# Half of the heads of each exponential tile added by an accumulating DMA on GpSimd's queue

## The edit

In the first three groups GpSimd issues, for each of key tiles 1 to 3, one DMA that reads heads 2 and 3 of the key tile and adds them to heads 2 and 3 of tile 0 in SBUF (128 partitions x 2 heads x 512 fp32, 512 KB), and then adds heads 0 and 1 itself with two instructions in place of four. The DMA of a key tile is issued after the DMA of the one before has landed. ScalarE waits for the DMA too before it overwrites a key tile, and TensorE before the row sums. The last group is as before.

```diff
+BY_DMA = 2
@@ semaphores
+        probs_added_dma = [sem(f"probs_added_dma_{kt}") for kt in range(1, NT)]
@@ row_sums, TensorE
                 if group < GROUPS * B - 1:
+                    pe.wait_ge(probs_added_dma[NT - 2], LDMA * (group + 1))
                     sum_buffer(n, g, 0, True, True)
@@ exp_tiles, ScalarE
                         act.wait_ge(probs_added, (NT - 1) * (group - 1) + kt + 1)
+                        act.wait_ge(probs_added_dma[kt], LDMA * group)
@@ add_to_first, GpSimd
-                for h4 in range(GH):
+                by_dma = BY_DMA if group < GROUPS * B - 1 else 0
+                if by_dma:
+                    heads = slice(GH - by_dma, GH)
+                    if kt > 1:
+                        pool.wait_ge(probs_added_dma[kt - 2], LDMA * (group + 1))
+                    pool.dma_start(probs[:, first, heads], probs[:, other, heads], accum_op=ALU.add
+                                   ).then_inc(probs_added_dma[kt - 1], LDMA)
+                for h4 in range(GH - by_dma):
                     last = pool.tensor_tensor(probs[:, first, h4], probs[:, first, h4], probs[:, other, h4], ALU.add)
                 last.then_inc(probs_added, 1)
```

## The computation

```python
def reference(x, adj, ...):        # x 16 x 512 x 256, adj 16 x 512 x 512
    x = _layernorm(x + _L0_gnn_ref(x, L0_gnn_W, L0_gnn_a, adj), axis=-1)
    x = _layernorm(x + _L1_gnn_ref(x, adj, Wq, Wk, Wv, Wg, bg), axis=-1)
    return x

def _L1_gnn_ref(x, adj, Wq, Wk, Wv, Wg, bg):
    NH, DK = 8, 32
    q, k, v = ((x @ W.T).reshape(b, n, NH, DK) for W in (Wq, Wk, Wv))
    scores = jnp.einsum('bqhd,bkhd->bhqk', q, k) / jnp.sqrt(jnp.float32(DK))
    scores = jnp.where((adj != 0)[:, None, :, :], scores, -jnp.inf)
    attn = jax.nn.softmax(scores, axis=-1)      # its row sums are what the change touches
    c = jnp.einsum('bhqk,bkhd->bqhd', attn, v).reshape(b, n, h)
    gate = jax.nn.sigmoid(jnp.concatenate([c, x], axis=2) @ Wg.T + bg)
    return gate * x + (1.0 - gate) * c
```

## Where the time went without the edit

| | before |
|---|---|
| median of three runs | 153.6 us |
| the profiled execution, its own time | 153.72 us |
| its span (slowest of 8 cores; the others 148.2 to 150.7) | 151.9 us |
| TensorE busy (matmuls) | 141.9 us, 93% |
| VectorE busy | 114.2 us, 75% |
| GpSimd busy | 87.5 us, 58% |
| ScalarE busy | 81.3 us, 53% |
| DMA queue of SyncE | 15.34 MB, 38.0% of 16 engines' span |

### One profiled run, no edit

One profiled execution on the slowest core, in us unless ns is written; L12 is line 12 of the kernel. 1 busy time (PEld: TensorE's weight loads), 2 busy tenths in 40 slices (PEclk: granted clock), 3 DMA queues, 4 the chain that ended last, 5 costly groups with the idle time before them and its releaser, 6 DMA issues.

```text
span 151.9 us, 2382 instructions; the slowest of 8 cores (148.2 to 151.9 us)
## 1 busy us (share of the span) xinstructions
PE 141.9 (93%) x769; PEld 95.1 (63%) x769; DVE 114.2 (75%) x302; ACT 81.3 (53%) x159; POOL 87.5 (58%) x98
## 2 busy tenths in 40 slices
PE   7999999999999999998999999989999999999840
PEld 7798998988768778673423543344465666354730
DVE  0185868778988999989626999599859709598591
ACT  3123779430635326556666973975736397554811
POOL 3301478014145950000799999999999943987430
PEclk9999999999999999999999999999999999999997
DMA  3799999600047996049405860000000000000404
GB/s 77 165 334 309 323 310 282 223 5 0 0 106 163 209 209 150 1 101 209 113 1 145 201 144 6 2 0 0 1 1 6 0 0 0 0 6 0 138 0 138
DMA packets 10050, 15.49 MB, mean 102 GB/s; under 512 B 1333, under 2 KB 3637, under 8 KB 10038
## 3 DMA queue, kind: packets, MB, share of 16 engines
q1 hardware_dynamic: 10038, 15.34, 38.0%
HBM read 7.87 MB, written 1.05 MB: 59 GB/s over the span
## 4 chain that ended last, share of the span: by engine, by line
PE 77%; DVE 9%; ACT 6%; SPq 3%; DMA 2%; issue 1%; POOLq 0%; POOL 0%; DVEq 0%; ACTq 0%
PE s_ps L487 10%; PE av_ps L543 9%; PE st_ps L524 6%; PE st_ps L626 6%; PE st_ps L515 4%; PE s_ps L439 4%; DVE s_ps L1061 4%; PE misc_ps L552 3%; PE work_ps L449 3%; SPq L318 3%; PE s_ps L586 2%; PE misc_ps L439 2%; PE s_ps L419 2%; PE work_ps L396 2%; PE st_ps L396 2%; PE work_ps L467 2%
## 5 line engine op out<-in xcount | busy, mean ns | idle before, releaser
L1327 POOL TENSOR_TENSOR probs<-probs 128x512 f32<-128x512 f32 x40 | 50.3, 1288 | 23.2 <-PE av_ps L543 22.3
L1061 DVE CUSTOM_DVE_ANT_0 s_ps<-s_ps,mask_q 128x512 f32<-128x512 f32 x64 | 44.1, 702 | 6.6 <-PE s_ps L487 6.3
L875 ACT ACTIVATE probs<-st_ps 128x512 f32<-128x512 f32 x50 | 28.7, 600 | 21.8 <-PE st_ps L524 14.7
L487 PE MATMUL s_ps<-k_stack,q_stack 96*128 96x512 f32 x64 | 27.2, 430 | 1.6 <-DVE row_max L1061 1.1
L524 PE MATMUL st_ps<-q_stack,k_stack 98*128 98x512 f32 x50 | 26.0, 534 | 0.1
L487 PEld LDWEIGHTS s_ps<-k_stack,q_stack 96*128 96x128 f32 x64 | 11.9, 188 | 15.5 <-DVE row_max L1061 10.3
L543 PE MATMUL av_ps<-probs,v 128*32 128x512 f32 x128 | 17.1, 604 | 0.0
L515 PE MATMUL st_ps<-mask_k,ident_bf 128*128 128x512 bf16 x33 | 12.8, 388 | 0.5 <-ACT xs L841 0.3
L524 PEld LDWEIGHTS st_ps<-q_stack,k_stack 98*128 98x128 f32 x50 | 9.7, 195 | 4.1 <-ACT st_ps L861 1.7
L626 PE MATMUL st_ps<-ones_row 128*128 128x128 f32 x38 | 8.8, 429 | 1.1 <-DVE minus_half L1165 1.1
L515 PEld LDWEIGHTS st_ps<-mask_k,ident_bf 128*128 128x128 bf16 x33 | 3.2, 97 | 10.5 <-ACT probs L875 6.5
(11 more groups left out here) (217 smaller groups left out, 309.6 us busy)
## 6 DMA issues: line engine op xcount, KB each, us to landing
q_stack<-q_parts SPq DMA_DIRECT2D x24, 128.0 KB, 2.4
k_stack<-xs SPq DMA_DIRECT2D x24, 128.0 KB, 2.5
probs<-in_adjT SPq DMA_DIRECT2D x2, 1024.0 KB, 12.3
adj_in<-in_adj SPq DMA_DIRECT2D x2, 1024.0 KB, 14.4
att<-in_xT SPq DMA_DIRECT2D x2, 512.0 KB, 8.7
y<-in_x SPq DMA_DIRECT2D x2, 512.0 KB, 14.6
out_x<-out_sb SPq DMA_DIRECT2D x4, 256.0 KB, 2.2
w_in<-in_w SPq DMA_DIRECT2D x1, 256.0 KB, 3.4
```

The lines of the kernel that those rows point to most:

```text
L487: pe.matmul(s_ps[:, tile % 2, :], q_stack[0:96, n, s, qt * P:(qt + 1) * P], k_stack[0:96, n, s, :], start=True, stop=True).then_inc(s_read ...
L875: act.activation(probs[:, buffer_of(n, g, kt), h4, :], st_ps_of(tile), ACT.Exp, scale=SCALE).then_inc(probs_ready, 1)
L1061: dve.tensor_tensor_reduce(s_ps[:, tile % 2, :], s_ps[:, tile % 2, :], mask_q[:, n, i % NT, :], 1.0, 2 * MASKED, ALU.add, ALU.max, row_max ...
L1327: last = pool.tensor_tensor(probs[:, first, h4], probs[:, first, h4], probs[:, other, h4], ALU.add)
```

## A guess before measuring

TensorE was taken to bound the stretch, with 77% of the chain that ended last and GpSimd none. Zero gain from GpSimd's relief and 1.2 us of waits gave 153.6 + 1.2 = 154.8 us, range 153.2 to 162 us.

## Timing with the edit

The kernel now needs 0.83% more time.

The kernel is slower: the ratio of the times is 1.0083, with a 95% interval of 1.0049 to 1.0116, which is 153.6 x 1.0083 = 154.9 us. The ratio rests on the fast runs alone and leaves out 13 of the 20 runs after the change, which took 156.2 to 159.6 us, while the slowest of the 20 before took 154.8 us. The median of all 20 is 157.4 us after and 153.6 us before, so most executions lost more than the ratio says. The profiled execution (158.78 us, span 156.9 us) is one of the 13; what follows is read from it.

A forecast was written before the change was run, and what follows sets the result against it.

The forecast's parts named there:

- the forecast 1.2 us: ScalarE's lateness at exponentials waiting for a DMA: about a third reaches TensorE, 0.4 us in each of three groups.
- GpSimd's relief: Two of four additions leave GpSimd, about 2.5 us per key tile, 22.5 us in all, off the chain: gain zero.
- The time of one DMA: Accumulating 512 KB DMA within SBUF: 5 to 7 us; a link up to 5.3 us or so costs nothing.
- The plain 512 KB in it: Copy part of the DMA: 6.0 us if half of 2.4 us grows with bytes, about 3.5 if mostly fixed.
- One of 6 us makes the exponential at 83.7 wait until 85.0: First group, second DMA of the chain: at 6 us ScalarE is 1.3 us late, once in each of three groups.
- The upper end of the forecast: If a link takes 8 us, the three groups lose about 4 us each; time near 162 us.

## Looking back

### Why the prediction was right, and where it was not

- **The direction came out, by another path, and the size by chance.** The prediction said slower, 154.8 us, from ScalarE waiting for the landing of the accumulating DMAs. The ratio of 1.0083 gives 154.9 us; the median of all 20 runs rose by 3.8 us, to 157.4 us, three times the forecast 1.2 us. The main loss was contention for the DMA engines.
- **GpSimd's relief is worth nothing: not contradicted.** It was reasoned that GpSimd stands on no path that sets the end (0% of the chain). With half of the additions left out in the first three groups and no DMA in their place, the kernel took 0.9982 of before (0.9949 to 1.0016), which does not exclude a gain of up to 0.5%, with GpSimd's busy time down from 87.5 to 65.1 us.
- **The time of one DMA, estimated at 5 to 7 us from a plain 128 KB transfer in 2.4 us: a little high.** The median to landing was 4.7 us on the slowest core, the range 4.6 to 6.7 us, and up to 7.6 us on others. The longest was the third, which ran beside the stacking transfers; with the change in the third group alone, where nothing is stacked, the range was 4.6 to 5.2 us. The plain 512 KB in it, put at 3.5 to 6.0 us, lands in 2.9 us.
- **"One of 6 us makes the exponential at 83.7 wait until 85.0": this step failed in its place and, as the main loss, in its effect.** The three DMAs of a group start one after another, and the step says that the second, if each takes 6 us, keeps ScalarE from overwriting its buffer in time. That exponential did not wait. The next one, which needs the third DMA, did, for 2.3 us on the slowest core and 2.0 to 3.6 us on all eight. The prediction's own rows point there: three links of 6 us from 73.0 end at 91.0, and that buffer is wanted at 89.3, so the third is 1.7 us late, more than the second's 1.3. The wait did not set the main loss: with the same DMAs and no wait for them by ScalarE or TensorE, the kernel took 1.0113 of before (1.0023 to 1.0203), with a median of 156.9 us. On three cores the chain that ended last does run through it, so it may be part of the 0.7 to 1.7 us that these cores lost. The upper end of the forecast also has a slip: three groups at 4 us are 12 us, which gives 165.6 us and not 162.
- **The step that was missing: who else uses the DMA engines at that time.** The prediction followed only the waits for the new DMA, and put its cost to other transfers at nothing, without a reason. From 80 to 96 us SyncE places the last group's q and k, and the DMA engines were already half busy (0.50); the accumulating DMAs took that to 0.91. The last six stacking issues took 8.8 us instead of 3.6, and the rows of maxima queued behind them, ready some 4 us before, reached TensorE late, for a stall of up to 3.5 us.
- **The clock was not in the sum.** On four of eight cores of the profiled execution the wait for the rows was 1.6 to 3.5 us, and the granted clock fell after it. On the slowest, TensorE ran at 0.50 of full clock (1.2 GHz) for 9.4 us; of the 6.5 us that this core lost there, 3.0 us are the stall and up to 3.5 us the clock. The four cores that waited 0.7 us or less kept their clock. The length of the wait alone does not decide it: in the kernel with the same DMAs but no wait for them one core waited 2.1 us and kept 1.00, and with the rows of maxima moved ahead of the last six stacking transfers one fell to 0.55 after 1.0 us (and 0.4 us for a row maximum). The Trainium skill, page "TensorE: Matmul & The Clock Gate", section "HAM oscillation — how this bites in real kernels", describes a wait for a DMA that drops the clock and makes the matmuls behind it slow; this case's trace agrees, with the matmuls with the values at 1.87 us for eight instead of 0.99.

**The main cause, outright:** an accumulating DMA of 512 KB holds the 16 DMA engines for 2.9 us, and on the slowest core four of the nine are in flight while SyncE issues its last transfers of q and k and the rows of maxima behind them. These issues stretch, the rows go out about 4 us after they were ready, and TensorE stands and then runs at the lower clock. The numbers that show it: the same DMAs with neither ScalarE nor TensorE waiting for them cost 1.0113 (two runs; the median of all six 156.9 against 153.7 us); the same bytes copied without accumulation (1.3 us of engine time each) cost 0.9999; and the change made only in the third group, where there is no stacking left, cost 0.9991. GpSimd's own work is no rival: its part of a key tile fell from 4.99 us to 0.87 + 2.82 us.

The Trainium skill, page "DMA: Bandwidth & Descriptors", section "Issuing engines are not separate DMA queues", says that transfers issued by different engines end on the same 16 DMA engines and interleave there; the trace agrees, with SyncE's issues stretched by DMAs that GpSimd had issued.

What stays open: how much ScalarE's waits for the DMA add to the change, and what the runs near 155 us lost by, as none of them has a trace. Which core gets the long stall goes, in the traces of the changed kernel and of the one without the waits, with a race of some tenths of a us: all six cores whose last row was issued 0.4 us or more after GpSimd's fifth accumulating DMA had it land in 3.8 to 4.5 us and waited 2.9 to 3.6 us, and the ten others waited at most 2.1 us. No run tests this by moving the DMA.

### What to carry to other kernels

Before work goes from an idle-enough engine to a DMA, look at what the DMA engines do in that stretch, and at which small, urgent transfer stands behind others in an in-order queue: it pays for the contention. An accumulating DMA took about twice the engine time of a copy of the same bytes here (2.9 against 1.3 us), and it cost nothing where SyncE had no transfers to stack (0.9991 in the third group) and much where the DMA engines were half busy already. Follow such a wait through all that stands behind it on the same engine: with the rows of maxima moved ahead in the queue, the kernel gained nothing (157.3 to 159.0 us), as ScalarE made these rows only after its wait for a DMA. In the changed kernel each of the four stalls of 1.6 to 3.5 us was followed by a stretch at the lower clock, so a late transfer can cost more than its lateness.

### What the runs showed of the hardware that was not expected

- Accumulation doubled the engine time of a DMA at the same packets and bytes: 16.4% of 156.9 us against 7.9% of 151.9 us for nine, 2.9 against 1.3 us each; the time to landing was 4.7 against 2.9 us.
- It also cost GpSimd more: the issue took 0.87 us against 0.57 us for the plain copy, and the additions behind it took 1.57 us each (median of 22) against 1.29 us. Half of the additions therefore took 2.82 us of a key tile's 4.99 us (the two overlap a little), not 2.5.
- With the DMA engines near full, SyncE's issue instructions themselves grew long: three took 4.99 us instead of 1.84. The delay shows as a busy queue, and in the waits of TensorE only as one line for the last small transfer.
- A 4 KB transfer issued 0.4 us or more after an accumulating DMA took 3.8 to 4.5 us to land (six cores, in the changed kernel and in the one with the same DMAs but no wait for them), against 1.8 to 2.7 us for those issued before it or less than 0.2 us after it (nine of the ten other cores have the landing).
